# Experts' first product: the high weight half over both halves of the rows in one 256-column matmul, the two sums added on VectorE

**Profiler page.** One profiled execution on the slowest core, in us unless ns is written; L12 is line 12 of the kernel. 1 busy time (PEld: TensorE's weight loads), 2 busy tenths in 40 slices (PEclk: granted clock), 3 DMA queues, 4 the chain that ended last, 5 costly groups with the idle time before them and its releaser, 6 DMA issues. The chain is left out here.

```text
span 713.4 us, 16028 instructions
## 1 busy us (share of the span) xinstructions
PE 532.2 (75%) x5585; PEld 378.6 (53%) x5585; DVE 428.9 (60%) x892; ACT 301.3 (42%) x486; POOL 147.1 (21%) x184
## 2 busy tenths in 40 slices
PE   0382779878888895737528899999854299999994
PEld 0261336556555664524314455565534288888884
DVE  7724566666766665465771777777467674444441
ACT  1074224565556546403304267676634132332231
POOL 1200001111211121100034401112132214334332
PEclk9995858999999986866768599999965599999998
DMA  8030573444434450000062659887293112122210
GB/s 257 3 108 21 106 150 96 110 118 109 112 91 95 105 149 24 1 0 1 0 137 67 181 131 166 163 201 137 61 335 119 29 17 39 28 42 38 36 26 1
DMA packets 73249, 64.34 MB, mean 90 GB/s; under 512 B 33326, under 2 KB 65750, under 8 KB 73190
## 3 DMA queue, kind: packets, MB, share of 16 engines
q1 hardware_dynamic: 61816, 41.78, 26.3%
q0 software_dynamic: 8224, 21.06, 11.4%
q10 hardware_dynamic: 3152, 0.71, 0.5%
HBM read 48.59 MB, written 15.92 MB: 90 GB/s over the span
## 5 line engine op out<-in xcount | busy, mean ns | idle before, releaser
L456 PE MATMUL PS<-QS,KS 112*120 112x100 f16 (+2 forms) x896 | 91.7, 227 | 18.4 <-ACT PT L519 16.8
L456 PEld LDWEIGHTS PS<-QS,KS 112*120 112x120 f16 (+2 forms) x896 | 79.7, 141 | 44.2 <-ACT PT L519 23.5
L567 DVE CUSTOM_DVE_ANT_0 PS<-PS,maskv 100x461 f32<-100x461 f32 x128 | 80.5, 647 | 15.9 <-PE PS L425 14.8
L570 DVE TENSOR_REDUCE mx<-PS 100x1 f32<-100x361 f32 x128 | 63.6, 529 | 33.5 <-PE PS L428 32.2
L519 ACT ACTIVATE PT<-PS 120x400 f32<-120x400 f32 (+1 forms) x128 | 63.2, 503 | 32.3 <-PE PS L456 30.0
L519 ACT ACTIVATE PT<-PS,ctxb 120x400 f32<-120x400 f32 (+1 forms) x96 | 56.9, 593 | 46.4 <-PE PS L456 44.7
L1946 PE MATMUL PS<-aT,WE 128*128 128x128 f16 x960 | 74.4, 222 | 0.3
L1946 PEld LDWEIGHTS PS<-aT,WE 128*128 x960 | 65.7, 99 | 7.4 <-issue 1.3
L425 PE MATMUL PS<-KS,QS 65*100 65x461 f16 x128 | 51.5, 407 | 12.5 <-DVE mx L567 11.8
L771 POOL TENSOR_SCALAR_AFFINE_SELECT PT<-PT 100x400 f32<-100x400 f32 x32 | 17.7, 554 | 191.4 <-ACT PT L519 191.4
L1961 PE MATMUL PS<-WE,hidden_high 128*128 x320 | 55.6, 272 | 1.4 <-DVE hidden_low L2123 1.4
(11 more groups left out here) (300 smaller groups left out, 1073.0 us busy)
## 6 DMA issues: line engine op xcount, KB each, us to landing
share<-in_L_ffn_w_dram POOLq DMA_DIRECT2D x13, 1024.0 KB, 8.2
k_scratch<-share SPq DMA_DIRECT2D x32, 180.5 KB, 2.7
KS<-k_scratch SPq DMA_DIRECT2D x32, 180.5 KB, 3.8
KS<-k_scratch SPq DMA_DIRECT2D x64, 90.2 KB, 6.0
QS<-q_scratch SPq DMA_DIRECT2D x64, 50.0 KB, 2.7
v_scratch<-xn SPq DMA_DIRECT2D x8, 385.7 KB
values_staged<-v_scratch SPq DMA_DIRECT2D x8, 385.7 KB
WE<-in_L_ffn_w_dram POOLq DMA_DIRECT2D x2, 1024.0 KB, 8.8
```

Source lines behind the costliest of these rows:

```text
L456: last = nc.tensor.matmul(bank[0:kn, i * T:(i + 1) * T], KS[p][:, h, k0:k0 + kn], QS[p][:, h, :], start=True, stop=True)
L567: nc.vector.tensor_tensor_reduce(rows, rows, maskv[:, :], 1.0, -BIG, ALU.add, ALU.max, mx[p][:, h:h + 1]).then_inc(s_smf, 1)
L570: nc.vector.tensor_reduce(mx[p][:, h:h + 1], sm_bank[h % 2][0:T, 0:TC], X, ALU.max).then_inc(s_smf, 1)
```

**Timings so far.**

- time, median of 3 (lowest to highest): 718.92 us (718.54 to 719.1)
- profiled execution: its time, its span: 715.18 us, 713.4 us
- TensorE matmul busy, of the span: 532.2 us (75%)
- TensorE weight loads busy: 378.6 us (53%)
- VectorE busy: 428.9 us (60%)
- stretch 600 to 650 us (experts): TensorE, loads, VectorE, ScalarE busy: 48.93, 43.01, 22.11, 15.01 of 50 us
- granted TensorE clock, 570 to 600 us, 600 to 650 us: 0.95, 1.00 of full speed

**Task.**

```python
logits = jnp.einsum('btd,de->bte', x, gate_w) + gate_b
scores = jax.nn.softmax(logits, axis=-1)
top2_scores, top2_idx = jax.lax.top_k(scores, 2)          # 8 experts, 2 for each row
onehot = jax.nn.one_hot(top2_idx, N_EXPERTS, dtype=x.dtype)
comb = jnp.einsum('btr,btre->bte', top2_scores, onehot)
h = jax.nn.relu(jnp.einsum('btd,edf->ebtf', x, w1) + b1[:, None, None, :])   # d = 256, f = 1024
y = jnp.einsum('ebtf,efd->ebtd', h, w2) + b2[:, None, None, :]
out = jnp.einsum('bte,ebtd->btd', comb, y)
```

**Modification.** In `hidden`, each pair (f, kc) had three matmuls of 128 columns into one accumulator. It now has one of 256 columns (high weights times high and low part of the rows, into two accumulators side by side) and one of 128 columns (low weights times the high part). PSUM now holds twice as much for a tile, so the two buffers are the two halves i of one tile instead of two tiles, and `hidden(a)` waits ahead of each half for that half's bias step of tile a-1. On VectorE each bias step is two additions with a semaphore between them.

```diff
-        WB = [PS[:, 2 * q:2 * q + 2, :].rearrange("p a (f n) -> p (a f) n", n=P) for q in range(2)]
+        WB = [PS[:, 2 * i:2 * i + 2, :].rearrange("p a (f l n) -> p (a f) l n", l=2, n=P) for i in range(2)]
...
+        s_rl = sem("hidden_low_part_added")
...
-                    if a >= 2:
-                        pe.wait_ge(s_r, 2 * (a - 1))
                     pe.wait_ge(s_wlo, ready)
                     for f in range(FC):
+                        i, fi = f // HF, f % HF
+                        if fi == 0 and a >= 1:
+                            pe.wait_ge(s_r, 2 * (a - 1) + i + 1)
                         for kc in range(KC):
                             o0 = kc * DF + f * P
-                            for m, l in ((0, 0), (0, 1), (1, 0)):
-                                last = nc.tensor.matmul(WB[a % 2][:, f, :], weights(ready, m, o0, o0 + P), xgT[a % 2][:, l, kc, :],
-                                                        start=(f % HF == 0 and kc == 0 and m == 0 and l == 0),
-                                                        stop=(f % HF == HF - 1 and kc == KC - 1 and m == 1),
-                                                        skip_group_check=True)
-                        if f % HF == HF - 1:
+                            nc.tensor.matmul(WB[i][:, fi], weights(ready, 0, o0, o0 + P), xgT[a % 2][:, :, kc, :],
+                                             start=(fi % 2 == 0 and kc == 0), stop=False, skip_group_check=True)
+                            last = nc.tensor.matmul(WB[i][:, fi, 0], weights(ready, 1, o0, o0 + P), xgT[a % 2][:, 0, kc, :],
+                                                    start=False, stop=(fi % 2 == 1 and kc == KC - 1),
+                                                    skip_group_check=True)
+                        if fi == HF - 1:
                             last.then_inc(s_hd, 1)
...
-                    nc.vector.tensor_tensor(rr[a % 2][:, fs, :], WB[a % 2][:, fs, :],
+                    nc.vector.tensor_tensor(rr[a % 2][:, fs, :], WB[i][:, :, 1],
                                             b1c[:, bass.ds(e, 1), fs].rearrange("p a f -> p (a f)").unsqueeze(2
-                                            ).to_broadcast([P, HF, P]), ALU.add).then_inc(s_r, 1)
+                                            ).to_broadcast([P, HF, P]), ALU.add).then_inc(s_rl, 1)
+                    dve.wait_ge(s_rl, 2 * a + i + 1)
+                    nc.vector.tensor_tensor(rr[a % 2][:, fs, :], WB[i][:, :, 0], rr[a % 2][:, fs, :], ALU.add
+                                            ).then_inc(s_r, 1)
```

**Effect.** The kernel now needs 0.96% more time.

The changed kernel takes 722.37 us, median of 10 runs (720.26 to 731.56), beside 717.72 us for the kernel before in 10 runs (708.49 to 721.96). The ratio is 1.0096, 95% interval 1.0049 to 1.0143: a small loss, where a gain of 9 us was forecast.

What follows compares the result with a forecast made beforehand. The prediction took TensorE's matmuls, with their loads and issue, to bound the expert tiles. A gain of 9 to 13.5 us, less 2 and perhaps 1 us at the start, left about 9 net: 710.0 us, range 706.0 to 714.5.

Steps and rivals of the forecast that it cites:

- TensorE sets the pace in the tiles: Expert tiles: the chain of waits runs through TensorE alone, hidden product 3.37 us for 48 matmuls, second product 2.62 us.
- what the short ones pay for is their own weight load and issue: Hidden product: a 128-column matmul at 70 ns costs more than half a 256-column one at 109 ns, through load and issue.
- the better of two cases: Hidden product: the short matmul comes down to tile 1's 56 ns, so a pair costs about 165 ns instead of 179.
- A pair at 165 to 179 ns, 0.5 to 0.75 us a tile, 9 to 13.5 us in all: Hidden product: sixteen pairs take 2.6 to 2.9 us instead of 3.4, a gain in some 18 tiles.
- VectorE stays off the path: Expert tiles: two more additions, about 0.7 us each, beside some 4.7 us of work in about 5.8, delay nothing.
- The start, 2 us and perhaps 1 more: Tile 1 waits for tile 0's first bias step: 2 us lost, perhaps 1 us more if idling lowers the clock.
- The strongest way to the other side: VectorE's doubled step with its semaphore holds TensorE over 0.6 us at every tile, about 722 us; chance of slower 0.06.

**Why the prediction missed.**

The missing gain has one cause and the loss another. In tiles 2 to 19 the first product (`hidden`) was paced for the most part neither by its matmuls nor by its weight loads: TensorE's queue also carries 31 register operations a tile that work out the weights' addresses, one every 112.5 ns or 3.49 us a tile, and the change keeps all 31. So the mean first product went from 3.62 us to 3.59. And at the start tile 1 must now wait for tile 0's bias step, which, with what follows from it, costs 4.9 us, as good as the whole 4.8 us by which the expert stage grew (145.4 to 150.2 us).

- **That TensorE sets the pace in the tiles** was right as to the queue, but the step from there failed: "what the short ones pay for is their own weight load and issue". With the addresses fixed in the old kernel (the choice of expert left out of the first product, so this measures a limit and is no kernel to use) the short matmuls, each with its own load, ran at 56 ns in tiles 1 to 19, and the kernel took 701.6 us (ratio 0.9775, interval 0.9706 to 0.9845). The 70 ns of before were two address operations, 225 ns, over three matmuls, made a little shorter in that tile by those that the sequencer had got through during the second product. Tile 1's 56 ns, which the forecast used as the better of two cases, were the hint: its queue had run ahead while tile 0 ran at 1.2 GHz.
- **A pair at 165 to 179 ns, 0.5 to 0.75 us a tile, 9 to 13.5 us in all**: measured about 225 ns where the sequencer is not ahead, and 0.03 us a tile gained. With the addresses fixed in the changed kernel the pair takes 165 ns in tiles 2 to 19, but the old three take 168 ns under the same condition. With the columns unchanged the merged matmul saves 0.04 us a tile (2.68 to 2.64 us) even where the addresses are no limit. The Trainium skill ("TensorE: Matmul & The Clock Gate", section "Back-to-back issue gap") gives columns over 2.4 GHz plus 2.5 ns for an isolated matmul, an estimate of 56 and 109 ns for these two; the traces agree, 56 ns a short one and 165 ns a pair. The same section of the Trainium skill gives about 81 ns for a sustained stream of 128-column pairs of load and matmul; here 48 in 2.68 us disagree, and the measurement decides.
- **VectorE stays off the path** was right for the steady tiles. With tiles 0 and 1 put back to the old scheme and the extra additions kept in the other 18, the stage took 145.6 us, the same as before.
- **The start, 2 us and perhaps 1 more**: right in kind, mis-sized. Against the old trace the wait adds 4.2 us; tile 1's first product takes 5.09 us in place of 2.77, since the granted clock fell from 2.4 to 1.2 GHz in the idle stretch, which adds 2.3; the old wait of the second product goes, which gives back 1.4; tile 0 was 0.2 shorter. The sum is 4.9 us. The forecast took the start at 2 us and let the clock cost perhaps 1 more; the clock cost 2.3, and the rest 2.6.
- **The strongest way to the other side** named about the right time, 722 us, for the wrong reason: VectorE's doubled step holding TensorE at every tile. It holds TensorE once.
- Behind the addresses stood a second limit that the forecast missed as well. With fixed addresses in the changed kernel the mean first product fell by almost 1 us, the period only by 0.7, from 6.74 to 6.03 us: the gather for a later tile is issued behind the scatter of an earlier one, and TensorE waited for its rows. With a fourth buffer for gathered rows on top of that the period fell to 5.58 us and the kernel to 697.9 us (ratio 0.9709, interval 0.9638 to 0.978).

What stays open: why the address operations come 112.5 ns apart, when each is recorded as 32 ns; why some gaps between them, often every eighth, are 140 ns and more; why the sequencer is ahead in some tiles and not in others that had no recorded wait; and why the stages ahead of the experts differ by up to 6 us between traces of the same code.

**What to carry to other kernels.**

Before merging matmuls to save issue, count all that stands on TensorE's queue between them: with weights chosen at run time the address operations can be the pace, and then fewer matmuls save nothing. Here it helped to take the address operations out; a kernel that keeps the choice of expert with fewer of them was not tried. A matmul slower than its columns in most tiles but not in one (70 ns here, 56 in tile 1) is a question to the sequencer's rows before it is a price to put into a sum. When a buffer scheme gives up a whole tile of slack, look at the first tiles, where the producer of that slack may still be busy with something else, and add what the idle stretch does to the clock.

**What the runs showed of the hardware.**

- An address operation on TensorE's queue took 112.5 ns of queue time in both kernels, whether two of them stood among three matmuls or among two.
- The sequencer can be ahead of TensorE: in nine of the changed kernel's tiles 2 to 19 three to eight pairs went at 165 ns before the pace fell to 225 ns, in eight there was no such lead, and after a first product at half clock (tile 1) the whole next one took 2.64 us.
- 128 x 128 weight loads, recorded with 94 to 98 ns each, did not slow matmuls of 128 columns: 56 ns a matmul for 48 in a row, each with its own load. The Trainium skill ("TensorE: Matmul & The Clock Gate", section "The mechanism") states that a weight load overlaps a matmul in flight only where their row groups differ, though it also lets one for the background weight buffer be pulled ahead of matmuls in flight; these traces, with loads of all 128 rows, disagree with the first of the two.
- An idle stretch of 4.0 us of TensorE ended at half clock (0.50 granted over the next 4.5 us); one of 1.4 us did not (1.00).
